# Order of the first loads, unread products on TensorE at the start, and new orders for the last slots

**Profiler page.** How to read it: one execution, slowest core, us unless ns; L and a number is a source line. 1 busy time by engine, 2 the same in 40 slices (tenths; PEclk the granted TensorE clock), 3 DMA queues, 4 the chain that set the end, 5 groups by cost and what they waited for, 6 DMA issues and landing times. The chain is left out here.

```text
span 375.1 us, 7536 instructions
## 1 busy us (share of the span) xinstructions
PE 338.9 (90%) x2147; PEld 299.6 (80%) x2147; DVE 317.8 (85%) x1059; ACT 286.6 (76%) x592; POOL 284.3 (76%) x257
## 2 busy tenths in 40 slices
PE   1999997899999999999999999999998999885565
PEld 1566876789999998998899889988997999764443
DVE  3479795999999989998999899989998989899731
ACT  2467776888998898989989899889888975744331
POOL 6011365699889798879887988898997886989861
PEclk9999999999999999999999999999999999999858
DMA  7700024201020312131312121312140102010011
GB/s 247 289 0 17 1 57 160 57 30 58 31 98 31 140 59 71 58 123 58 89 58 114 56 73 63 134 58 73 57 140 32 44 29 114 0 57 30 28 56 56
DMA packets 13646, 27.58 MB, mean 74 GB/s; under 512 B 1515, under 2 KB 3870, under 8 KB 13606
## 3 DMA queue, kind: packets, MB, share of 16 engines
q1 hardware_dynamic: 12934, 26.55, 20.9%
q10 hardware_dynamic: 544, 0.52, 0.5%
q0 software_dynamic: 128, 0.03, 0.0%
HBM read 18.66 MB, written 8.45 MB: 72 GB/s over the span
## 5 line engine op out<-in xcount | busy, mean ns | idle before, releaser
L889 PE MATMUL b_g<-kn,xn 128*128 128x256 f32 x256 | 60.8, 380 | 0.0
L836 PE MATMUL b_y<-m_sb,q_t 128*128 128x256 f32 x232 | 59.7, 380 | 0.0
L383 POOL TENSOR_TENSOR kn<-kk,rstd 128x512 f32<-128x512 f32 x32 | 34.0, 1063 | 32.7 <-DVE rstd L1158 32.6
L394 POOL TENSOR_TENSOR late<-xin,bc 128x512 f32<-128x512 f32 x32 | 41.1, 1284 | 18.8 <-DMA bc<-bc_rows 18.2
L889 PEld LDWEIGHTS b_g<-kn,xn 128*128 128x128 f32 x256 | 46.5, 190 | 5.9 <-POOL kn L383 0.6
L518 ACT ACTIVATE late<-late,shift,rstd 128x256 f32<-128x256 f32 x64 | 34.9, 593 | 15.5 <-DVE shift L1165 15.0
L375 POOL TENSOR_TENSOR h_lo<-h,h_hi 128x512 fp32r<-128x512 f32 x28 | 36.0, 1287 | 12.7 <-ACT h_hi L553 12.6
L408 POOL TENSOR_TENSOR late<-late,bc 128x512 f32<-128x512 f32 x32 | 41.0, 1283 | 1.5 <-ACT late L518 1.1
L401 POOL TENSOR_TENSOR late<-late,bc 128x512 f32<-128x512 f32 x32 | 40.9, 1279 | 1.5
L836 PEld LDWEIGHTS b_y<-m_sb,q_t 128*128 128x128 f32 x232 | 39.5, 190 | 3.0
L416 POOL TENSOR_TENSOR t<-late,inv 128x512 fp8e4<-128x512 f32 x32 | 33.7, 1053 | 8.8 <-DVE inv L1292 8.8
(11 more groups left out here) (174 smaller groups left out, 1063.6 us busy)
## 6 DMA issues: line engine op xcount, KB each, us to landing
xin<-in_L_attn_x_dram SPq DMA_DIRECT2D x32, 256.0 KB, 2.7
out_dram<-late SPq DMA_DIRECT2D x32, 256.0 KB, 2.0
bc<-bc_rows SPq DMA_DIRECT2D x8, 768.0 KB, 4.3
late<-in_L_wmod_dram SPq DMA_DIRECT2D x1, 1024.0 KB, 8.2
v_bc<-v_rows_d SPq DMA_DIRECT2D x8, 128.0 KB, 3.6
late<-in_L_wmod_dram SPq DMA_DIRECT2D x1, 512.0 KB, 5.7
w_in<-in_L_attn_Wk_dram ACTq DMA_DIRECT2D x1, 256.0 KB, 2.7
w_in<-in_L_attn_Wq_dram ACTq DMA_DIRECT2D x1, 256.0 KB, 3.0
```

Of the source, the lines that this page charges most:

```text
L383: g.tensor_tensor(kn[:, p % 2].rearrange("p t (h i) -> p (t h) i", i=HD), kk[:, p % 2].rearrange("p (h i) -> p h i", i=HD), rstd[:, (p + C ...
L394: g.tensor_tensor(pair(xs[:, p % 2]), xin[:, p % RING], row(B_SHIFT, p), ALU.add).then_inc(S["xs_ready"], 1)
L836: return mm(dst, lhs, rhs, start=False, stop=last, is_transpose=is_transpose, skip_group_check=True)
L889: last = mm(bank_g[:, m * D:(m + 1) * D], xn[:, p % 4, t, m * P:(m + 1) * P], kn[:, p % 2, t], start=(p % PPB == 0 and t == 0 and m == 0), ...
```

**Starting point.**

| what | before |
|---|---|
| time, median of 3 runs | 375.28 us (373.89 to 377.25) |
| the profiled execution's own time, and its span | 377.0 us, 375.1 us |
| mean granted TensorE clock | 0.981 |
| TensorE busy | 338.9 us (90%) |
| VectorE busy | 317.8 us (85%) |
| ScalarE busy | 286.6 us (76%) |
| GpSimd busy | 284.3 us (76%) |

**Reference program.**

```python
mod = (silu(c) @ wmod).reshape(8, 6, 1, 256)          # c: 8 x 256, wmod: 256 x 1536
sa, ca, ga, sb, cb, gb = (mod[:, i] for i in range(6))
ga, gb = (sign(g) * maximum(abs(g), 0.25) for g in (ga, gb))
h = layernorm(x) * (1 + ca) + sa
q = elu(h @ Wq + bq) + 1;  k = elu(h @ Wk + bk) + 1    # 16 heads of 16
k = k / sqrt(sum(k * k) + eps)
y = h + ((q @ k.T) @ (h @ Wv + bv)) @ Wo + bo          # no softmax
x = x + ga * (layernorm(y) * gamma + beta)
h = layernorm(x) * (1 + cb) + sb
x = x + gb * (dequantised(quantised(h)) @ dequantised(quantised(w)).T + bias)
```

**Change tried.** The loads of c and of the three bias rows move from SyncE's queue to ScalarE's, and those of wk and wq from ScalarE's queue to SyncE's, behind the first columns of wmod and the second pair of x. TensorE runs two products of the identity with itself as soon as the identity is there, and nine more after the transposes of c; nobody reads them. The written-out lists of the last slots are put in another order on all five engines; no step is added or dropped there.

```diff
@@ loads on SyncE
-            sp.dma_start(c_in, c).then_inc(loaded["c"], 16)
-            for n, r in enumerate((bk, bq, bo)):
-                sp.dma_start(bias_row[:, n * D:(n + 1) * D], r.rearrange("(a d) -> a d", a=1)
-                             ).then_inc(loaded["bias_row"], 16)
             sp.dma_start(xin[:, 0], x_pairs[0]).then_inc(x_loaded[0], 16)
             sp.dma_start(wmod_sb[:, :, 0:2 * D], wmod_v[:, :, 0:2 * D]).then_inc(loaded["wmod_sa_ca"], 16)
             sp.dma_start(xin[:, 1], x_pairs[1]).then_inc(x_loaded[1], 16)
+            sp.dma_start(w_in[:, :, D:2 * D], rows(wk)).then_inc(loaded["wk"], 16)
+            sp.dma_start(w_in[:, :, 0:D], rows(wq)).then_inc(loaded["wq"], 16)
             sp.dma_start(xin[:, 2], x_pairs[2]).then_inc(x_loaded[2], 16)
             sp.dma_start(wmod_sb[:, :, 2 * D:], wmod_v[:, :, 2 * D:]).then_inc(loaded["wmod_rest"], 16)
+            sp.dma_start(w_in[:, :, 2 * D:], rows(wv)).then_inc(loaded["wv"], 16)
             sp.dma_start(xin[:, 3], x_pairs[3]).then_inc(x_loaded[3], 16)
-            sp.dma_start(w_in[:, :, 2 * D:], rows(wv)).then_inc(loaded["wv"], 16)
             sp.dma_start(wf[:], rows(w_ffn)).then_inc(loaded["wf"], 16)
+            sp.dma_start(wo_sb[:], rows(wo)).then_inc(loaded["wo"], 16)
             sp.dma_start(xin[:, 4], x_pairs[4]).then_inc(x_loaded[4], 16)
-            sp.dma_start(wo_sb[:], rows(wo)).then_inc(loaded["wo"], 16)
@@ loads on ScalarE
-            for n, name, w in ((1, "wk", wk), (0, "wq", wq)):
-                act.dma_start(w_in[:, :, n * D:(n + 1) * D], w.rearrange("(c p) n -> p c n", p=P)
-                              ).then_inc(loaded[name], 16)
+            act.dma_start(c_in, c).then_inc(loaded["c"], 16)
+            for n, r in enumerate((bk, bq, bo)):
+                act.dma_start(bias_row[:, n * D:(n + 1) * D], r.rearrange("(a d) -> a d", a=1)
+                              ).then_inc(loaded["bias_row"], 16)
@@ TensorE
+            def start_clock(n):
+                for _ in range(n):
+                    mm(b_f[:, 0:P], ident[:], ident[:], start=True, stop=True)
+
             pe.wait_ge(setup["constants"], 1)
+            start_clock(2)
             pe.wait_ge(loaded["c"], 16)
             for m in range(DC):
                 last = tr(b_q[:, m * BATCH:(m + 1) * BATCH], c_in[:, m * P:(m + 1) * P], ident[0:BATCH, 0:BATCH])
             last.then_inc(setup["c_psum"], 1)
+            start_clock(9)
@@ last slots: the list of GpSimd's last pairs, as one of five
-            x_plus_shift(31); h2_scaled(29); quantised(28); h2_shifted(29); dequantised(28); h2_scaled(30)
-            gated_weight_low(7); quantised(29); h2_shifted(30); dequantised(29); quantised(30); h2_scaled(31)
+            x_plus_shift(31); quantised(28); h2_scaled(29); h2_shifted(29); gated_weight_low(7); dequantised(28)
+            quantised(29); dequantised(29); h2_scaled(30); h2_shifted(30); h2_scaled(31); quantised(30)
             h2_shifted(31); dequantised(30); quantised(31); dequantised(31)
...
```

More of the change, by code:

```diff
@@ L310, in _ @@
             load_x(25); store(13); load_v_row(5); load_x(26); store(14); load_x(27); store(15); load_rows(5)
-            load_x(28); store(16); store(17); load_v_row(6); load_x(29); load_x(30); store(18); load_x(31)
+            load_x(28); store(16); load_x(29); store(17); load_v_row(6); load_x(30); store(18); load_x(31)
             store(19); load_rows(6); store(20); store(21); load_v_row(7); store(22); store(23); load_rows(7)
@@ L477, in _ @@
                 slot(s)
[L478 to L487, removed]
+            x_plus_shift(21); gated_weight_low(5); h_low(26); quantised(18); dequantised(18); h2_scaled(19)
@@ new lines, in _ @@
+            h2_shifted(19); normalised_k(25); x_plus_shift(22); h_low(27); quantised(19); normalised_k(26)
+            dequantised(19); h2_scaled(20); x_plus_shift(23); h2_shifted(20); h_low(28); quantised(20)
+            dequantised(20); normalised_k(27); h2_scaled(21); h2_shifted(21); quantised(21); dequantised(21)
+            h_low(29); h2_scaled(22); h2_shifted(22); normalised_k(28); x_plus_shift(24); x_plus_shift(25)
+            h_low(30); quantised(22); normalised_k(29); h2_scaled(23); h2_shifted(23); dequantised(22); h_low(31)
@@ L488, in _ @@
+            gated_weight(6); quantised(23); dequantised(23); normalised_k(30); x_plus_shift(26); h2_scaled(24)
+            h2_shifted(24); normalised_k(31); x_plus_shift(27); h2_scaled(25); quantised(24); h2_shifted(25)
+            dequantised(24); gated_weight_low(6); x_plus_shift(28); quantised(25); dequantised(25); x_plus_shift(29)
+            h2_scaled(26); h2_shifted(26); gated_weight(7); quantised(26); h2_scaled(27); h2_shifted(27)
             dequantised(26); x_plus_shift(30); quantised(27); h2_scaled(28); h2_shifted(28); dequantised(27)
-            x_plus_shift(31); h2_scaled(29); quantised(28); h2_shifted(29); dequantised(28); h2_scaled(30)
@@ L728, in _ @@
                 slot(s)
[L729 to L748, removed]
@@ L749, in _ @@
-            guesses(38); normalised_x1(30); seed_f(28); xd_high(28); logs(39); guesses(39); normalised_x1(31)
-            xd_high(29); seed_f(29); seed_f(30); xd_high(30); xd_high(31); seed_f(31)
+            exp_q(21); normalised_x1(17); seed_y(19); exp_k(24); xd_high(16); normalised_x(25); seed_q(22)
+            k_squared(24); seed_f(16); make_h(25); h_high(25); exp_q(22); logs(26); guesses(26); g_copied(5)
+            seed_q(23); seed_k(25); normalised_x1(18); normalised_x(26); exp_q(23); seed_y(20); copy_m(5)
@@ new lines, in _ @@
+            xd_high(17); exp_k(25); seed_q(24); seed_f(17); k_squared(25); gated_weight_high(5); make_h(26)
+            h_high(26); logs(27); guesses(27); seed_k(26); columns(7); exp_q(24); seed_f(18); normalised_x1(19)
+            seed_y(21); exp_k(26); xd_high(18); normalised_x(27); seed_q(25); k_squared(26); make_h(27); h_high(27)
+            exp_q(25); logs(28); guesses(28); seed_k(27); seed_q(26); normalised_x1(20); seed_y(22); exp_k(27)
+            normalised_x(28); seed_f(19); k_squared(27); make_h(28); h_high(28); seed_k(28); xd_high(19); logs(29)
@@ new lines, in _ @@
+            guesses(29); exp_q(26); exp_k(28); normalised_x1(21); seed_y(23); k_squared(28); xd_high(20); seed_k(29)
+            normalised_x(29); seed_f(20); seed_q(27); g_copied(6); make_h(29); logs(30); guesses(30); h_high(29)
+            normalised_x1(22); normalised_x(30); xd_high(21); copy_m(6); seed_y(24); exp_k(29); make_h(30)
+            k_squared(29); seed_f(21); h_high(30); exp_q(27); seed_k(30); logs(31); guesses(31); seed_q(28)
+            normalised_x1(23); normalised_x(31); seed_y(25); exp_k(30); make_h(31); k_squared(30); h_high(31)
@@ new lines, in _ @@
+            seed_k(31); xd_high(22); logs(32); guesses(32); seed_f(22); exp_q(28); gated_weight_high(6); exp_k(31)
+            seed_y(26); seed_q(29); seed_f(23); k_squared(31); normalised_x1(24); xd_high(23); logs(33); guesses(33)
+            exp_q(29); normalised_x1(25); seed_y(27); seed_q(30); seed_f(24); seed_y(28); g_copied(7); exp_q(30)
+            logs(34); guesses(34); seed_q(31); copy_m(7); xd_high(24); exp_q(31); normalised_x1(26); seed_y(29)
+            seed_y(30); seed_y(31); xd_high(25); logs(35); guesses(35); seed_f(25); normalised_x1(27); logs(36)
@@ L752, in _ @@
+            guesses(36); xd_high(26); normalised_x1(28); seed_f(26); logs(37); guesses(37); seed_f(27)
+            gated_weight_high(7); xd_high(27); normalised_x1(29); logs(38); guesses(38); seed_f(28); xd_high(28)
+            normalised_x1(30); logs(39); guesses(39); xd_high(29); normalised_x1(31); seed_f(29); seed_f(30)
+            xd_high(30); xd_high(31); seed_f(31)
         @block.tensor
@@ L1024, in _ @@
             project_f(15); project_k(24); transpose_xd(16, ("h_ready", 25)); project_y(19)
[L1025 to L1033, removed]
@@ L1039, in _ @@
[L1039 to L1042, removed]
-            transpose_xd(30, ("xd_hi_ready", 30)); project_f(30); transpose_xd(31, ("xd_hi_ready", 31))
-            project_f(31)
+            transpose_x(25, ("xd_lo_ready", 17)); project_q(22); accumulate_g(23); project_f(16); kv_product(5)
@@ new lines, in _ @@
+            project_q(23); m_product(5); transpose_xd(17, ("h_ready", 26)); project_k(25); project_y(20)
+            transpose_x(26, ("xd_lo_ready", 18)); project_f(17); project_q(24); accumulate_g(24); project_k(26)
+            transpose_xd(18, ("h_ready", 27)); project_y(21); transpose_x(27, ("xd_lo_ready", 19)); project_q(25)
+            accumulate_g(25); project_f(18); project_k(27); project_y(22); transpose_x(28, ("h_ready", 28))
+            project_q(26); transpose_xd(19, ("h_ready", 29)); accumulate_g(26); project_k(28); project_f(19)
@@ new lines, in _ @@
+            transpose_xd(20, ("xd_lo_ready", 20)); accumulate_g(27); project_y(23)
+            transpose_x(29, ("xd_lo_ready", 21)); project_q(27); kv_product(6); project_f(20)
```

(92 more changed lines are left out.)

4 lines of the change are left out of this document (removed).

**Outcome.** Change in run time: -1.4%.

| what | before | after |
|---|---|---|
| time, median of 12 runs each | 377.39 us (373.89 to 380.52) | 371.11 us (369.64 to 373.20) |
| ratio, with its 95% interval | | 0.9855 (0.9818 to 0.9891) |
| the profiled execution's own time, and its span | 377.0 us, 375.1 us | 373.2 us, 370.7 us |
| mean granted TensorE clock | 0.981 | 0.972 |

The kernel is 1.45% faster, about 5.5 us. The ratio leaves out runs more than 1.5% above the fastest of the same kernel, here and in the experiments, so it is not the quotient of the medians. The page's busy times of VectorE, ScalarE and GpSimd are as before (GpSimd 284.3 us both times); TensorE has 344.6 us instead of 338.9, and 5.4 of these 5.7 us are the unread products (1.22 + 4.21).

What follows compares the result with a forecast made beforehand. The prediction took TensorE to bound the head, a throughput-bound middle at over 90% busy TensorE, and a serial chain at low occupancy in the drain. Sum: 375.3 - 3.5 (head) - 0.5 (reordering) = 371.3 us, range 367.5 to 374.8.

Steps and rivals of the forecast that it cites:

- the head: Start of the kernel up to the first k projection, bound by TensorE: earlier loads and a faster clock win 3.5 us.
- the reordered last slots: End of the kernel: reordering removes no work and GpSimd's work stays the same; 0.5 us won, with 2 us either way.
- wmod lands sooner: Start of the kernel: wmod's first columns, loaded earlier without wk and wq alongside, start the modulation 1.5 to 2.5 us sooner.
- The unread products cost nothing: Start of the kernel, on TensorE: the sum held no cost for the unread products; unsaid, with no size given.
- the case that the products do not raise the clock: Start of the kernel: if the clock is not raised, or falls again in the gap, some 1.5 us of gain remain.
- The products may bring the fast level before the modulation: Start of the kernel, on TensorE: 3.55 + 2.07 + 3.58 us would shrink by 45%, some 4.2 us.
- a way to lose: wk and wq land later, holding back ScalarE's copy; with the clock not held and 2 us drain waits, 377 us.
- What is won in the head reaches the end: From first pair to last: the gain arrives almost whole, because the middle is throughput-bound at over 90% busy TensorE.
- Nothing in the drain feeds the clock: End of the kernel, a serial chain at low occupancy: the change does nothing for TensorE's granted clock, 0.83 and 0.63 before.

**Why the prediction came out right, and where it was not.**

The forecast was 371.3 us and faster; measured were 371.11 us, ratio 0.9855 (0.9818 to 0.9891), a gain of about 5.5 us. The time was right; the terms of its sum were not. It gave the head 3.5 us and the reordered last slots 0.5. The main cause of the gain is the last slots: with them alone, the old loads and no products, the kernel was about 4.0 us faster than before (ratio 0.9895, 0.9853 to 0.9938). That the time came out within 0.2 us is luck: two misses of opposite sign met, and they left the gain too small by some 1.5 us, while the forecast started from 375.3 us, where the kernel before had 377.39 over all its runs.

**wmod lands sooner, by 1.5 to 2.5 us.** Right in kind and too low. Issued at 1.25 us instead of 2.54, and with wk and wq behind it, wmod's first columns land 4.2 us after their issue instead of 5.7, at 5.45 us instead of 8.2: 2.8 us sooner. The Trainium skill, "DMA: Bandwidth & Descriptors", "Issuing engines are not separate DMA queues", has the loads that SyncE and ScalarE start run on the same 16 engines. The trace is in line with it: the same load took 5.7 us from issue to landing with wk and wq issued beside it on the other queue, and 4.2 with them behind it; over all profiled executions it took 5.3 to 6.1 us in the first way and 3.8 to 4.2 in the second. With the loads changed alone, the modulation started at 5.34 us instead of 8.35, the first square of k (a step of ScalarE behind the first k projection) came 3.45 us ahead of before and the kernel was 0.993 (0.989 to 0.997) of it, about 2.6 us.

**The unread products cost nothing.** This stood in the sum without being said, and it is the step that failed in the head. Until 6.98 us TensorE was at the products while wmod lay ready from 5.45. Without them the modulation started at 5.16 us and the first square of k came 3.70 us ahead of before, with them 1.21 us. That is the size of the head's term: 1.2 us instead of 3.5 in the profiled kernel. The forecast held out some 1.5 us for the case that the products do not raise the clock, and took the middle between that and the case that they do.

**The products may bring the fast level before the modulation.** They did not in the kernel after: the bias products took 2.07 us as before, against 1.13 for the same shape at the fast level. In two other profiled executions with the same products (the new head with the old last slots, and the kernel with more products in the drain) they did, 1.13 us for the bias products, and still the lead at the first square of k was only 2.55 and 2.28 us: TensorE then waited 1.2 to 1.5 us for ScalarE's first normalised pair, and the gate rows took 3.58 us at the slow level again. That wait is the one the prediction named as a way to lose: wk and wq land later on SyncE's queue, ScalarE waited 2.5 and 2.9 us for wq before it copied the weights, and the normalised pair comes behind the copy. In the kernel after ScalarE waited 2.06 us for wq too, but its pair was there before the slow bias products had ended. A fast level in the head was worth less than the start that it cost. Over whole runs the kernels with and without the products can't be told apart (0.9855 and 0.9875).

**What is won in the head reaches the end.** It does as far as the last slots: 1.21 us at pair 0, 1.02 at pair 20; with the loads alone 3.45 and 3.65.

**The last slots: 0.5 us, since no work is removed and GpSimd's work stays the same.** With the new last slots alone the gain was about 4.0 us. GpSimd's busy time stayed the same, 284.3 us, but its waits did not, and that is the step that failed. The page before shows 18.2 us of its idle time behind the broadcast of a batch's rows; 7.4 of them fell between 230 and 345 us, before pairs 20, 24 and 28. After, there are none in that stretch, and GpSimd was busy there for 4 us more (102.9 instead of 98.6 us, summed over the stretches of the windows view). The first of the three can be followed: VectorE's final sum of pair 15 (its add before the store) started at 235.82 us instead of 238.61, and the load of the rows, which stands behind that store in SyncE's queue, was issued at 236.97 instead of 239.75.

Taking the same waits out of the old order, by loading the rows early, won 2.7 us up to the final sum of pair 24, as the new order did (2.3 us), but not a time that could be told at the end (0.9987, 0.9943 to 1.0032). Part of both numbers belongs to the profiled execution of before, in which the rows for pair 24 landed 7.4 us after issue. In two other executions with the old last slots they landed after 4.5 and 4.2 us, GpSimd did not wait for them, and 1.1 and 1.3 us were won up to that sum with no step moved. So about half of what the new order shows up to there is that one slow landing; the rest, about 1 us, is in line with the other two waits gone.

The larger part comes behind. From the final sum of pair 24 to that of pair 27 the three executions with the new last slots (without added products in the drain) took 18.7 to 19.4 us and the four with the old ones 21.3 to 22.8; from there to the last sum the new ones took 22.5 to 23.0 us and the old ones 19.8 to 21.6. That was not traced to a single step of the lists, and its cause stays open.

**Nothing in the drain feeds the clock.** Right. The granted clock was 0.50 and 0.58 there after the change, lower than before (0.83 and 0.63), and the projections of pairs 28 to 30 took 3.4 to 3.8 us. With unread products around them they took 2.0 us, the clock stayed at 1.00, and the way from the final sum of pair 24 to the last one took 38.6 us instead of 41.3. So the low clock takes back part of what the new order wins: the lead over before was 5.9 us at pair 27 and 4.4 at the end. In whole runs the kernel with these products had 0.9820 (0.9768 to 0.9871) of the time before, which overlaps with the 0.9855 of the kernel after.

**What to carry to other kernels.**

An in-order engine that waits in a hand-written list is a place where an order can win without removing work: look for the wait with the largest sum on the busiest chain of the last stage, and see whether ready steps stand behind it, or whether another engine's list can let the load start sooner. Filler products on TensorE ahead of a load whose landing they outlast delay the work they are meant to help. In a drain, where the engine is idle anyway and a product comes soon, they kept the clock at 1.00 here, though a gain in whole runs is not shown. Compare an order with more than one execution of the old one before a difference is put down to it. And split a sum by experiment even when its total comes out right: here 375.3 - 3.5 - 0.5 and 377.4 - 1.2 - 4.0 give 371.3 and 372.2.

**What the runs showed of the hardware.**

- The slow level in the head ends at another time in each execution, also with the same kind of work before it: the eight products of the first k projection took 2.61 us from 18.39 before, 2.70 from 17.10 after and 2.11 from 15.20 without the products. The same eleven unread products raised the clock before the modulation in two of three profiled executions.
- The level fell again over a short gap: after the bias products at the fast level (1.13 us) and 1.2 us of idle time, the four transposes took 1.11 us (0.66 at the fast level) and the gate rows 3.58 us for eight products, at a granted clock of 0.54 from 10 to 15 us.
- The broadcast of 768 KB of rows mostly landed 4.3 us after its issue. In three of eight profiled executions one that was issued alone took longer: 7.4 us at 275.95 us in the kernel before, and 6.8 and 6.6 us at 198 us with the new head and old last slots and with products in the drain, where GpSimd was held up 2.4 us more than before, which cost the whole lead of the head. Why was not tried.
